# Segment one-hots 80 columns wide in a two-network graph kernel, with node work two slots sooner and the sums cleared by ScalarE

### Which function is being tuned?

```python
# first network: a message per edge, summed into the nodes
ef = relu(edge_attr @ We1 + be1) @ We2 + be2
ef = ef * sigmoid(ts @ Wt + bt)
msg = relu(concat([x[row], ef], 1) @ Wn1 + bn1) @ Wn2 + bn2
x = layernorm(x + segment_sum(msg, col) + x)
# second network: twice, with degree = edges per node
agg = segment_sum(x[src], dst) / maximum(deg, 1)
h   = agg @ Wr + br + x @ Wo          # relu after the first layer
# at the end: layernorm(x + h)
```

### Which lines change?

`WF` = 80 becomes the width of a group's window in the one-hots, matmuls, adds, the kept copies and the guard; the general path keeps `WN` = 128. `HOOKS` falls by two, and the units' slots (`IN_SLOTS`) with it. The memset of `sums` on GpSimd is replaced by six copies of zeros on ScalarE, one ahead of the first turn and one behind each turn of chunks 2 to 6.

```diff
-    WN = P
+    WN, WF = P, 80
@@
-    HOOKS = NS - GAP * NCH + 1
+    HOOKS = NS - GAP * NCH - 1
     IN_SLOTS = HOOKS - 1
@@
-    kept = nc.dram_tensor("kept_onehots", (NG - KEEP, P, TPG * WN), f32, kind="Internal").ap()
+    kept = nc.dram_tensor("kept_onehots", (NG - KEEP, P, TPG * WF), f32, kind="Internal").ap()
@@
-        onehot = [onehot2[:, 0, :, :], onehot2[:, 1, :, :], later[:, 0, :, :], later[:, 1, :, :]]
+        onehot = [a[:, v, :, :].rearrange("p j n -> p (j n)")[:, 0:TPG * WF].rearrange("p (j n) -> p j n", j=TPG)
+                  for a in (onehot2, later) for v in range(2)]
+        wide_onehot = onehot2[:, 0, :, :]
@@
+            nc.gpsimd.memset(zero_c[:, :], 0.0).then_inc(s["zero_source"], 1)
@@
-            nc.gpsimd.memset(sums[:, :, :], 0.0).then_inc(s["zeroed"], 1)
@@
+            all_sums = sums[:, :, :].rearrange("p a n -> p (a n)")
+
+            def clear_sums(a, b):
+
+                nc.scalar.copy(all_sums[:, a:b], zero_c[:, :].to_broadcast((P, b - a))).then_inc(s["zeroed"], 1)
+
+            act.wait_ge(s["zero_source"], 1)
+            clear_sums(0, 2 * NP - 2 * (NCH - 2) * CN)
             turn(0, 0, 0)
             turn(0, 1, 1)
             act.wait_ge(s["src_in"], 64)
             nc.scalar.copy(src_g[:, :, :], src_i[:, :, :]).then_inc(s["src_cast"], 1)
-            with act.Fori(1, NCH // 2) as i:
-                for u in range(2):
-                    turn(0, 2 * i + u, u)
-            turn(0, NCH - 1, 0)
+            for c in range(2, NCH):
+                turn(0, c, c % 2)
+                clear_sums(2 * NP - 2 * (NCH - c) * CN, 2 * NP - 2 * (NCH - c - 1) * CN)
@@
                 def window(oh, signal):
+                    n = oh.shape[2]
@@
-                            nc.tensor.matmul(ps_d, ones16[:, :], half, start=(j == 0), stop=(j == TPG - 1))
+                            nc.tensor.matmul(ps_s[:, n:2 * n], ones16[:, :], half, start=(j == 0), stop=(j == TPG - 1))
@@
-                        last = nc.tensor.matmul(ps_s[:, 0:WN], data[:, j, :], oh[:, j, :], start=(j == 0), stop=(j == TPG - 1))
+                        last = nc.tensor.matmul(ps_s[:, 0:n], data[:, j, :], oh[:, j, :], start=(j == 0), stop=(j == TPG - 1))
@@
-            nc.vector.tensor_scalar(flag[:, :], over_f[:, :], float(WN), None, ALU.is_ge).then_inc(s["lists_ready"], 1)
+            nc.vector.tensor_scalar(flag[:, :], over_f[:, :], float(WF), None, ALU.is_ge).then_inc(s["lists_ready"], 1)
@@
-            dve.wait_ge(s["zeroed"], 1)
+            dve.wait_ge(s["zeroed"], 1 + NCH - 2)
@@
-                    o, new = acc_a[:, bass.ds(at, WN)], ps_s[:, 0:WN]
+                    o, new = acc_a[:, bass.ds(at, WF)], ps_s[:, 0:WF]
```

More of the change, by code:

```diff
@@ L142, in gnn_program @@
         eps_c = sb("eps_c", [P, 1])
+        zero_c = sb("zero_c", [P, 1])
         ARENA = 97216
@@ L221, in gnn_program @@
         ps_t, ps_h, ps_e, ps_z, ps_s, ps_u = B[:6]
-        ps_d = ps_s[:, WN:2 * WN]
         ps_run, ps_perm = ps_u[:, 0:NT], ps_u[:, 64:64 + 2 * NT].rearrange("p (a t) -> p a t", a=2)
@@ L255, in gnn_program @@
             "build_consts", "pool_lists", "list_masks", "list_bits", "dst_copied", "counted", "cells_done", "summed", "over2_done", "over2_turned",
-            "oh_mask", "masks_done", "ranked", "run_done", "slots_done", "unit_done", "perm_out", "tile_masks", "tiles_done", "tiles_out",
+            "oh_mask", "zero_source", "masks_done", "ranked", "run_done", "slots_done", "unit_done", "perm_out", "tile_masks", "tiles_done", "tiles_out",
             "x3_hi", "x3_rest", "x3_mid", "x3_done", "dense_unit", "dense_added")}
@@ L616, in _ @@
             nc.gpsimd.memset(eps_c[:, :], EPS).then_inc(s["consts"], 1)
-            nc.gpsimd.iota(short_of[:, :], pattern=[[W[0] - W[1], NB]], base=WN - W[0], channel_multiplier=0,
+            nc.gpsimd.iota(short_of[:, :], pattern=[[W[0] - W[1], NB]], base=WF - W[0], channel_multiplier=0,
                            allow_small_or_imprecise_dtypes=True).then_inc(s["consts"], 1)
@@ L1067, in window @@
                             half = oh[:, j, :].bitcast(bf16).rearrange("p (n t) -> p t n", t=2)[:, 1, :]
-                            nc.tensor.matmul(ps_d, ones16[:, :], half, start=(j == 0), stop=(j == TPG - 1))
+                            nc.tensor.matmul(ps_s[:, n:2 * n], ones16[:, :], half, start=(j == 0), stop=(j == TPG - 1))
                     for j in range(TPG):
-                        last = nc.tensor.matmul(ps_s[:, 0:WN], data[:, j, :], oh[:, j, :], start=(j == 0), stop=(j == TPG - 1))
+                        last = nc.tensor.matmul(ps_s[:, 0:n], data[:, j, :], oh[:, j, :], start=(j == 0), stop=(j == TPG - 1))
                     last.then_inc(signal, 1)
                 if general:
-                    oh = onehot[0]
+                    oh = wide_onehot
                     with pe.Fori(0, NWIN - 1) as w:
@@ L1359, in _ @@
             dve.wait_ge(s["prep"], 1)
-            link(nc.vector.tensor_scalar(base[:, :], lo[:, :], float(NP - WN), None, ALU.min))
+            link(nc.vector.tensor_scalar(base[:, :], lo[:, :], float(NP - WF), None, ALU.min))
             link(nc.vector.tensor_tensor(over[:, :], hi[:, :], base[:, :], ALU.subtract))
@@ L1368, in _ @@
             link(nc.vector.tensor_reduce(due[:, :], past_due[:, :, :], AX.X, ALU.add))
-            link(nc.vector.scalar_tensor_tensor(out=late[:, :], in0=due[:, :], scalar=float(WN - 1), in1=lo[:, :],
+            link(nc.vector.scalar_tensor_tensor(out=late[:, :], in0=due[:, :], scalar=float(WF - 1), in1=lo[:, :],
                                                 op0=ALU.add, op1=ALU.subtract))
@@ L1410, in _ @@
             nc.vector.tensor_tensor(span_hi[:, :], span_hi[:, :], short_of[:, :], ALU.add)
-            link(nc.vector.tensor_scalar(span_lo[:, :], span_lo[:, :], -float(WN), None, ALU.mult))
+            link(nc.vector.tensor_scalar(span_lo[:, :], span_lo[:, :], -float(WF), None, ALU.mult))
             link(nc.vector.tensor_reduce(over2[:, :], span_hi[:, :], AX.X, ALU.max))
@@ L1417, in _ @@
             link(nc.vector.tensor_reduce(most[0:CA, :], B[0][0:CA, 0:NB * CC], AX.X, ALU.max))
-            nc.vector.scalar_tensor_tensor(out=over2[0:CA, :], in0=most[0:CA, :], scalar=-1.0, in1=over2[0:CA, :],
+            nc.vector.scalar_tensor_tensor(out=over2[0:CA, :], in0=most[0:CA, :], scalar=float(WF - 1 - P), in1=over2[0:CA, :],
                                            op0=ALU.add, op1=ALU.max).then_inc(s["over2_done"], 1)
@@ L1437, in _, with one_hots @@
             dve.wait_ge(s["weights"], 16 * 15)
-            dve.wait_ge(s["zeroed"], 1)
-            def one_hots(seq, cols_ap, v, signal):
+            dve.wait_ge(s["zeroed"], 1 + NCH - 2)
+            def one_hots(to, cols_ap, signal):
                 for j in range(TPG):
-                    last = nc.vector.tensor_scalar(onehot[v][:, j, :], iota[:, :], cols_ap(j), None, ALU.is_equal)
+                    last = nc.vector.tensor_scalar(to[:, j, :], iota[:, 0:to.shape[2]], cols_ap(j), None, ALU.is_equal)
                 last.then_inc(signal, 1)
@@ L1449, in fast_one_hots @@
                 wait(dve, oh_out[v], 16 * kept_too)
-                one_hots(None, lambda j: dst_rel[:, bass.ds(l * TPG + j, 1)], v, s["oh_done"])
+                one_hots(onehot[v], lambda j: dst_rel[:, bass.ds(l * TPG + j, 1)], s["oh_done"])
             def fast_add(ph, l):
                 seq = done_before(ph, False) + l
-                at = dve.value_load(base_row[0:1, bass.ds(l + first_of(ph, False), 1)], min_val=0, max_val=NP - WN)
+                at = dve.value_load(base_row[0:1, bass.ds(l + first_of(ph, False), 1)], min_val=0, max_val=NP - WF)
                 dve.wait_ge(s["seg_done"], seq + 1)
@@ L1457, in fast_add @@
                 if ph == 0:
-                    o = sums[:, :, bass.ds(at, WN)]
-                    new = ps_s[:, 0:2 * WN].rearrange("p (a n) -> p a n", a=2)
+                    o = sums[:, :, bass.ds(at, WF)]
+                    new = ps_s[:, 0:2 * WF].rearrange("p (a n) -> p a n", a=2)
                 else:
-                    o, new = acc_a[:, bass.ds(at, WN)], ps_s[:, 0:WN]
+                    o, new = acc_a[:, bass.ds(at, WF)], ps_s[:, 0:WF]
                 nc.vector.tensor_tensor(o, o, new, ALU.add).then_inc(s["acc_done"], 1)
@@ L1557, in window @@
                     dve.wait_ge(s["gen_rel"], seq * NWIN + w + 1)
-                    one_hots(None, lambda j: rel_w[:, j:j + 1], 0, s["gen_oh"])
+                    one_hots(wide_onehot, lambda j: rel_w[:, j:j + 1], s["gen_oh"])
                     dve.wait_ge(signal, value)
@@ L1561, in window @@
                         o = degree[:, bass.ds(at, WN)]
-                        nc.vector.tensor_tensor(o, o, ps_d, ALU.add)
+                        nc.vector.tensor_tensor(o, o, ps_s[:, WN:2 * WN], ALU.add)
                     o = acc_a[:, bass.ds(at, WN)]
```

### What does the profiler show before the change?

The page is one execution under the profiler, slowest core; times in us unless marked ns, Lnnn a source line. Parts: engine busy times, 40 slices in busy tenths (PEclk is TensorE's granted clock), DMA queues, the critical chain, the costliest instruction groups (busy, mean ns, idle before and its releaser), DMA issues.

```text
span 1886.1 us, 40274 instructions
## 1 busy us (share of the span) xinstructions
PE 1711.2 (91%) x12057; PEld 1351.6 (72%) x12057; DVE 1461.6 (77%) x4431; ACT 947.1 (50%) x1676; POOL 1355.2 (72%) x1361
## 2 busy tenths in 40 slices
PE   5799999999999989888989799999998799999975
PEld 5578877777777777777778666677777576677765
DVE  6888877777777778777877777778999777779835
ACT  1355555555555556566657645454433444554412
POOL 5677777777777777777777477777776677777771
PEclk8799999999999999999999899999999899999988
DMA  6444545444454456566557433333335333334463
GB/s 161 136 131 136 138 136 129 130 132 127 129 135 128 130 161 186 164 181 186 173 170 201 138 87 94 95 100 95 109 109 168 100 96 99 100 96 110 109 173 110
DMA packets 183511, 249.17 MB, mean 132 GB/s; under 512 B 32701, under 2 KB 109458, under 8 KB 183322
## 3 DMA queue, kind: packets, MB, share of 16 engines
q1 hardware_dynamic: 140826, 159.95, 29.3%
q0 software_dynamic: 42496, 87.12, 17.8%
HBM read 214.18 MB, written 32.76 MB: 131 GB/s over the span
## 4 chain that ended last, share of the span: by engine, by line
PE 47%; POOL 19%; DVE 17%; issue 12%; DVEq 3%; ACT 1%; DMA 1%; SPq 0%; ACTq 0%
POOL rows L655 19%; PE bank L1276 17%; PE bank L1070 8%; PE bank L1261 6%; PE bank L1116 3%; PE bank L1110 3%; PE bank L1103 3%; DVE OD L1511 2%; DVE OS L1505 2%; PE bank L1024 2%; DVEq L1454 1%; DVE efT L1601 1%; DVE rank L1488 1%; PE bank L1095 1%; DVE sums L1462 1%
## 5 line engine op out<-in xcount | busy, mean ns | idle before, releaser
L655 POOL DMA_INDIRECT rows<-table,src_idx x1328 | 1329.9, 1001 | 477.8 <-issue 387.8
L904 ACT CAST abuf<-bank 128x444 bf16<-128x444 f32 (+3 forms) x686 | 306.2, 534 | 327.6 <-PE bank L1261 323.0
L1276 PE MATMUL bank<-abuf,x 128*128 128x444 bf16 (+3 forms) x1372 | 365.1, 348 | 0.0
L734 ACT ACTIVATE msg<-msg 128x512 f32<-128x512 f32 x196 | 123.8, 632 | 404.5 <-DVE msg L1594 404.2
L1511 DVE TENSOR_SCALAR OD<-iota_w,perm_dst 128x68 f16<-128x68 f16 (+15 forms) x1568 | 303.4, 282 | 0.0
L1116 PEld LDWEIGHTS bank<-wn,efT 128*128 128x128 f32 x1568 | 208.2, 193 | 95.1 <-issue 94.7
L741 ACT ACTIVATE tw<-tsb,cols 128x512 f32<-128x512 f32 x196 | 258.3, 1318 | 0.1
L1505 DVE TENSOR_TENSOR OS<-iota,perm_lo 128x1024 f16<-128x1024 f16 x216 | 198.5, 947 | 71.2 <-PE bank L1261 70.6
L1594 DVE TENSOR_TENSOR msg<-bank,rows 128x512 f32<-128x512 f32 x196 | 134.6, 687 | 143.9 <-PE bank L1116 97.1
L1276 PE MATMUL bank<-abuf,x3l 128*128 128x444 bf16 (+3 forms) x686 | 238.3, 347 | 0.0
L1110 PE MATMUL bank<-h,we 128*128 128x512 f32 x392 | 205.5, 606 | 31.0 <-DVE efT L1601 30.0
(11 more groups left out here) (175 smaller groups left out, 2427.8 us busy)
## 6 DMA issues: line engine op xcount, KB each, us to landing
tsb<-in_edge_weight SPq DMA_DIRECT2D x196, 256.0 KB
ea<-in_edge_attr SPq DMA_DIRECT2D x196, 128.0 KB
rows<-table,src_idx POOLq DMA_INDIRECT x1328
onehot<-kept_onehots SPq DMA_DIRECT2D x68, 256.0 KB, 2.8
dst_abs<-kept_onehots SPq DMA_DIRECT2D x68, 256.0 KB
kept_onehots<-onehot SPq DMA_DIRECT2D x38, 256.0 KB
kept_onehots<-dst_abs SPq DMA_DIRECT2D x38, 256.0 KB
table<-done_rows SPq DMA_DIRECT2D x19, 448.0 KB, 3.9
```

The costliest lines, as they stand in the source:

```text
L655: nc.gpsimd.indirect_dma_start(rows[:, u, j, :], None, table[ph][:, :], bass.IndirectOffsetOnAxis(ap=src_idx[:, g * TPG + j:g * TPG + j + ...
L904: last = nc.scalar.copy(abuf[:, n % 2, k, 0:WIDTH[p]], tile_banks[k][:, 0:WIDTH[p]])
L1276: last = nc.tensor.matmul(B[6 + p % 2][:, 0:WIDTH[p]], x3[:, t, part, :] if part < 2 else x3l[:, t, :], abuf[:, n % 2, k, 0:WIDTH[p]], sta ...
```

### How fast was the old version?

| | |
|---|---|
| median of 3 runs | 1886.36 us (1886.04 to 1888.36) |
| the profiled execution | 1887.81 us, span 1886.1 us |
| granted TensorE clock, mean | 0.973 |
| TensorE busy | 1711.2 us (91%) |
| VectorE busy | 1461.6 us (77%) |
| GpSimd busy | 1355.2 us (72%) |
| ScalarE busy | 947.1 us (50%) |

### Did it help?

Run time went down by 0.6%.

The changed kernel took 1874.17 us (1869.12 to 1881.44, 7 runs) against 1886.3 us before (1885.19 to 1888.36, 7 runs), a ratio of 0.994 with a 95% interval of 0.9918 to 0.9961. So 12 us were won of the 26 forecast. The median of those runs lies inside the stated range of 1845 to 1875 and near its top; the forecast itself was 1860. The changed kernel's own runs spread over 12 us, those of before over 3.

The account below looks back on a forecast made before the run. It took GpSimd's gathers to bound the message phase, TensorE the dense phases, and a memset-held cast to delay the head. Head 7 + message phase 3 + dense phases 2 x 8 = 26 us off 1886.4, so 1860 us, between 1845 and 1875.

Parts of the forecast that it names:

- The head: Before the first gather: GpSimd's memset holds VectorE's cast; without it VectorE is free some 9 us sooner, 7 counted.
- The message phase: GpSimd's row gathers bound this phase; narrower one-hots win at most 5 us from small waits, 3 in the sum.
- The dense phases: In the two dense phases TensorE runs full; the change was to save 8 us in each.
- Two slots forward: Dense phases: earlier node work takes two cheap slots out of the crowded stretch; with chunk five sooner, 3 us a phase.
- Chunk five done sooner: Dense phases: chunk five finishes sooner as node work moves two slots forward; together counted at 3 us a phase.
- The segment matmuls: Dense phases: 80 columns for 128 saves at most 23 us a phase; weight loads leave a fifth, 5 us.
- The general path: Strongest way to the other side: the guard at 80 trips on this data, over 5000 us; given little.

### Why was the prediction wrong in its size?

The forecast was 26 us, from 1886.4 to 1860, with a range of 1845 to 1875. The kernel got faster, as forecast, but by 12 us, to 1874.2. The main cause of what is missing is the part that moves the node work two slots sooner: it was counted as a gain of 3 us in each dense phase and is a loss. With that part alone undone the kernel took 1864.5 us, and on the kernel before that part alone cost 6.3 us (1891.0 against 1884.7). What carried the gain are the other two: the clears alone gave 8.8 us, the width alone 17.6. That the time still fell inside the stated range is in part luck: the message phase won about 10 us more than forecast, which covers much of that loss.

- **The head, forecast at 7 of 9 us: right, and slightly low.** The forecast took GpSimd's 10.55 us memset to hold VectorE's cast. With the clears moved and nothing else the cast took 0.69 us instead of 10.10, the first gather started at 41.5 us instead of 51.6, and the whole was 8.8 us faster. The memset had started at 11.76 us and the cast at 12.76, and the two ended within 0.6 us of one another. The Trainium skill, "SBUF — State Buffer", section "Who interferes with whom", calls the ports that VectorE and GpSimd share an exclusive lock: against a VectorE instruction in a mode that uses both port pairs, a cast being one that can, whichever was issued first has them for its whole instruction, and the other blocks. The trace agrees, with the cast at 0.69 us alone and ending with the memset beside it.
- **The message phase, forecast at 3 us: the term was mis-sized.** That the gather queue bounds it was right. But that no more than small waits could be won left out that the gather instructions themselves get shorter. With the width alone changed this phase went from 1025.3 to 1012.3 us: 5.8 us less in the gathers, 7.0 less in their waits for the message add. VectorE's one-hot operation went from 304 to 276 ns there, and its add into both sums from 414 to 312; whether these are what shortens the gathers was not tested.
- **The dense phases, forecast as bound by TensorE: right among the units, and only there.** In the first dense phase of the kernel before, TensorE was busy 298.3 of the 301 us of the units' slots. In the 61 us behind them it was busy 50.3 and VectorE 57.6, of which 34.5 went to six reciprocals of the node work, 5.75 us each. And the gather queue is not far behind: 272 gathers with their issue gaps filled 368 of the phase's 395 us.
- **Two slots forward, forecast at 3 us a phase for taking cheap slots out of the crowded stretch: this is the step that failed.** The forecast put no price on the two slots once they lie behind the units, though it named the 9.67 us that a pair takes there. VectorE adds each group's window into the sums, one add a slot, and these adds show what the slots took. In the first dense phase taking two of them out from among the units saved next to nothing: the 80 units took 299.1 us in 54 slots and 298.4 in 52 at 80 columns, 301.4 and 300.6 at 128. So the node work began hardly sooner either: its first reciprocal started 313.7 us after the phase's first gather instead of 314.4. Behind the units the two slots more cost their full length: 70.1 us instead of 60.6 to the last window add, and 70.1 instead of 61.1. So the phase rose from 392.2 us (80 columns, old slots) to 402.5 and 400.7 in two profiles, where the queue's waits for the segment matmuls rose from 7.8 to 17.9 and 21.1 us.
- **What sets the length of those slots: read from the traces, in part open.** A slot of units in the changed kernel takes 5.72 us on average (5.63 before) and four gathers with their gaps 5.4 (368 us x 4 / 272), so the queue, which has buffers for four groups, stops among the units. At the end of the changed kernel's phase it is what everything waits for: from 1385 to 1446 us gathers are 73% of the chain that ended last. With the packing alone kept and the node work back at its slots, the kernel still took 1874.8 us and that phase 402.2, but there that chain has no gather among its first entries, and the node work itself began later, its first reciprocal at 322.8 us. So the queue's waits explain the changed kernel's end and not every kernel with packed units.
- **Chunk five done sooner: true, and worth less than what came with it.** In the second dense phase the first window add came 11.7 us after the first gather instead of 17.8 with the node work at its old slots. But from the units' last slot to the last window add it took 90.5 us instead of 81.0, and from there to the end 17.9 instead of 12.7. Most of that added 5 us is the clock's: TensorE was busy 0.8 of the 3 us from 1852 to 1855, its granted clock then stood at the lower level of 1.2 GHz until about 1869 us, and the last chunk's products, 21 pairs of records that need 4.7 us at 0.22 us a pair, ran mostly at 0.43 a pair and took 7.6 us. In the last 30 us the granted clock averaged 0.72 of 2.4 GHz in both profiles of the changed kernel, and 0.82 with the node work at its old slots. The end of the first dense phase has the same 7.6 us of products in the changed kernel. How much of the runs' spread of 12 us the clock makes stays open.
- **The segment matmuls, 5 us a phase as a fifth of 23: a fair size for the first phase.** Among the units eight took 1.05 us at 128 columns (the forecast's 1.14 is from among the node work) and 1.01 at 80, not the 0.66 that the columns alone would give (1.05 x 80/128). Each loads 128 columns of weights either way. In the Trainium skill, "TensorE: Matmul & The Clock Gate", the section "Back-to-back issue gap" has the pace of alternating loads and matmuls set by both. The trace agrees, as 48 columns fewer took 0.04 us off eight matmuls; no run changed the loads. The width gave the first dense phase 3 to 5 us in two profiles, of which 0.04 us a group in 68 groups makes up 2.7 at most. In the second it gave 5.0 us in one profile and cost 0.7 in the other.
- **The general path, given little:** not taken. The guard at 80 held for this data. The groups that span about 64 nodes are those at the far end, where a node has the fewest edges.

The parts do not add exactly: clears and width together gave 20.2 us (1864.5 from 1884.7), not 26.4. With 4 and 5 runs that spread over 11 to 13 us that may be noise, and it was not settled. The phases' lengths are from one profile each, and the one with the node work at its old slots is that kernel's shortest run, 8 us under its median, so the phases' losses read from it are rather too large.

### What carries over to other kernels?

Before work is moved out of a crowded stretch, price it at both ends: what the stretch gets shorter by (here 0.7 us for two slots, as the units alone filled TensorE), and what the same work costs where it goes (here 9 us and more). A phase can be bound by one engine in one part and by another in the next, so read busy times by part: the share of TensorE over the whole hid that VectorE was 94% busy behind the units. And add an engine's issue gaps to its work, as a share of busy time leaves them out; here that made a queue that filled 93% of a phase look like 73%. Last, a big memset on GpSimd is worth a look whenever a VectorE operation on the critical path starts while it runs, as the wait is charged to VectorE's row and not to the memset.

### What was unexpected of the hardware?

- A gather of 128 rows by GpSimd has a median of 944 ns in the message phase and 947 in the first dense phase, with 0.30 us of issue behind it, but in that dense phase the mean is 1066 ns, with single ones up to 2.7 us. With narrower windows the mean in the message phase fell from 963 to 956 ns, 5.8 us over 784 gathers.
- A VectorE cast of 128x1024 took 10.10 us beside a GpSimd memset and 0.69 without it. ScalarE's cast of the same shape took 1.06 us in both kernels.
- An f32 segment matmul hardly answered to its width between 128 and 80 columns: 1.05 to 1.01 us for eight.
- A VectorE reciprocal of 128x896 f32 took 5.75 us, where an elementwise operation of two inputs of that shape took 1.09. Six of them fill 34.5 of 60 us behind the units.
